# GpSimd converts each scatter's row numbers itself, one column at a time, and ten result buffers stand in place of six

## The chip, the cores and the metric

The kernel runs on one core of one Trainium2 chip. A core has five engines that run their own instruction streams and meet at semaphores: TensorE (PE in the profile, with its weight loads as PEld), VectorE (DVE), ScalarE (ACT), GpSimd (POOL) and SyncE (SP), which here only issues DMAs. The metric is device time in microseconds (us) for one execution.

## What is computed

One block of a model on x of shape (32, 128, 128), in float32: gated cross attention to a context of 120 tokens with 16 heads, and then a gated mixture of experts over 4096 tokens, of which each goes to the two best of eight experts.

```python
x = x + tanh(g_xattn[0]) * xattn(layernorm(x), ctx, ctx, Wq, ..., attn_mask)
x = x + tanh(g_ffn[0]) * ffn(layernorm(x), ...)

# ffn, with T = 4096 tokens, D = 128, FF = 512, 8 experts, top 2
scores = x_flat @ gate_w + gate_b
topk_vals, topk_idx = top_k(scores, 2)
combine_w = zeros((T, 8)).at[tok, topk_idx].add(softmax(topk_vals))
h = relu(einsum('td,edf->etf', x_flat, w1) + b1)
y = einsum('etf,efd->etd', h, w2) + b2
out = einsum('te,etd->td', combine_w, y)
```

## The kernel before

The 32 batches are eight groups of four. A *round* (`round_(k)`, k from 0 to 37, one such function for each engine) carries the attention of batch k, and beside it the small steps of the groups before: normalising, gate scores, and `route(F, part)`, which finds for group F the two experts of each token and the place of each copy of a token in a list sorted by expert.

The sorted list is the DRAM tensor `zs`. `scatter(F, part, parts)` on GpSimd writes it: eight indirect DMAs for a group, each of 128 rows of 132 floats, out of the tile `z2`. The row numbers are one column of `posu` (unsigned integers), which VectorE converts from `posf` (float32) for the whole group at line 1147.

The experts work on tiles of 256 rows of `zs` (`TS`; a half is 128 rows, `TH` = 2). There are two super-batches, `SB = (6, 2)`: 16 tiles from the first six groups and 23 from the rest, 39 in all. SP loads a tile's rows (`zin`) and its expert's weights (`wbuf`, four buffers, each freed by the result of an older tile). A half goes through these steps: TensorE transposes its rows (line 746) and VectorE copies them to `zT` (1221, 1225); TensorE makes half of the hidden units (line 718, into the PSUM banks T and U by turns) and ScalarE takes them through a ReLU into `H` (856); TensorE makes the result (line 740, into the banks S and O by turns); VectorE adds the bias into `yo` (1231); GpSimd scatters the 128 rows of `yo` to their tokens' places in the DRAM tensor `res` (`scatter_out`, line 970). The row numbers are a column of `dpos`, which VectorE makes from `dsum` and `own` for a whole tile (line 1218, written as unsigned integers). At the end `combine` reads `res` back as `yg` and adds it to x.

The order is fixed by hand. The tiles of the first super-batch begin in round 33, while the last two groups (F = 6 and 7) are still being routed; so the scatters of these two groups stand in GpSimd's queue between the scatters of results. `PLAN` deals out the halves to rounds 33 to 37, and what is left runs after the last round without anything beside it. GpSimd takes its queue strictly in order: a scatter that waits holds up all that stand behind it.

`yo` has `NYO` = 6 buffers of a tile, so 12 halves. VectorE waits ahead of line 1231 until the scatters of the tile six tiles ago have landed. `dpos`, `dsum` and `own` have `NDP = NYO + 4` buffers.

Of the kernel before, what the change touches and what calls it, by code (L numbers as in the profile page):

```python
# [9 lines left out]
ALU = mybir.AluOpType  # L10
# [34 lines left out]
SB0 = [sum(SB[:b]) for b in range(NB)]  # L45
LAST = [SB0[b] + SB[b] for b in range(NB)]
TS = 256
TH = TS // 128
# [17 lines left out]
NTAB = 13  # L66

ZW, Z_TOK, Z_EXP = D + 4, D, D + 1
NYO = 6
NDP = NYO + 4  # L70

TRASH = 2 + NDP * TS
# [153 lines left out]
def build(nc, x, ctx, mask, g_x, g_f, wq, bq, wk, bk, wv, bv, wo, bo, gate_w, gate_b, w1, b1, w2, b2,  # L226
          ident, sel, iota, hmask, out):
    with ExitStack() as es:
        def sb(name, shape, dt=F32):
            return es.enter_context(nc.sbuf_tensor(name, shape, dt))  # L230
# [4 lines left out]
        def sem(name):  # L235
            return es.enter_context(nc.semaphore(name))
# [58 lines left out]
        z2 = sb("z2", [128, 2, GB, ZW])  # L295
# [19 lines left out]
        idxf = sb("idxf", [128, GB, 2])  # L315
# [10 lines left out]
        posf = sb("posf", [128, NG, 2, GB])  # L326
        posu = sb("posu", [128, NG, 2, GB], U32)
# [21 lines left out]
        H = sb("H", [128, 2, NC, TS])  # L349
        yo = sb("yo", [128, NYO, TH, D])  # L350
        dpos = sb("dpos", [128, NDP, TH], U32)
        dsum = sb("dsum", [128, NDP, TH])
        own_i = sb("own_i", [128, NDP * TH], I32)
        own = sb("own", [128, NDP, TH])
# [60 lines left out]
        y_ready = sem("y_ready")  # L415
        yo_done = sem("yo_done")
        dsum_done = sem("dsum_done")
        y_out = [sem(f"y_out{r}") for r in range(NYO)]
        yg_in = [sem(f"yg_in{r}") for r in range(NYG)]
        comb_first = sem("comb_first")  # L420
# [497 lines left out]
        def _(pool):  # L918
# [22 lines left out]
            def residual_base(G):  # L941

                if G >= 1:
                    freed(pool, "PROJ", G - 1)
                nc.gpsimd.tensor_tensor(xb[:], group_x(G), bo_sb[:].unsqueeze(1).broadcast_to((128, GB, D)),
                                        ALU.add).then_inc(xb_done, 1)

            def scatter(F, part, parts):

                if part == 0:  # L950
                    if F == 0:
                        pool.wait_ge(zs_clear, 16)
                    pool.wait_ge(z2_done, F + 1)
                    pool.wait_ge(route_step, at(F, ROUTE, R_POS))
                for i in range(GB):
                    for k in range(2):
                        if (2 * i + k) * parts // (2 * GB) != part:
                            continue
                        nc.gpsimd.indirect_dma_start(  # L959
                            out=zs, out_offset=bass.IndirectOffsetOnAxis(ap=posu[:, F, k, i:i + 1], axis=0),  # L960
                            in_=z2[:, F % 2, i, :], in_offset=None).then_inc(scat[F % 2], 16)

            def scatter_out(b, i):

                q = rows_out(i)
                if q is None:
                    return
                n, h = N0[b] + q // TH, q % TH
                pool.wait_ge(yo_done, TH * N0[b] + q + 1)
                nc.gpsimd.indirect_dma_start(  # L970
                    out=res, out_offset=bass.IndirectOffsetOnAxis(ap=dpos[:, n % NDP, h:h + 1], axis=0),
                    in_=yo[:, n % NYO, h, :], in_offset=None).then_inc(y_out[n % NYO], 16)

# [62 lines left out]
        def _(dve):  # L1036
# [55 lines left out]
            def route(F, part):  # L1092

                count = [(0, 0, ROUTE_1, R_COUNT, R_COUNT, R_POS)[part]]

                def then(ins, needed=True):
                    count[0] += 1
                    ins.then_inc(route_step, 1)
                    if needed:
                        dve.wait_ge(route_step, at(F, ROUTE, count[0]))  # L1100

                if part == 0:
                    ready(dve, "GATE", F)
                    v.tensor_tensor(gs[:], bank("GATE", F)[:, 0:GB * NE].rearrange("p (i e) -> p i e", i=GB),
                                    bg_sb[:].unsqueeze(1).broadcast_to((128, GB, NE)),
                                    ALU.add).then_inc(e_free, 1)
                elif part == 1:
                    freed(dve, "GATE", F)
                    apart()
                    for i in range(GB):  # L1110
                        ins = v.max(top[:, i, :], gs[:, i, :])
                    then(ins)
                    apart()
                    for i in range(GB):
                        ins = v.max_index(idx[:, i, :], top[:, i, :], gs[:, i, :])
                    then(ins)
                    then(v.tensor_tensor(diff[:], top[:, :, 1], top[:, :, 0], ALU.subtract), False)
                    then(v.tensor_copy(idxf[:], idx[:, :, 0:2]))
                    assert count[0] == ROUTE_1
                elif part == 2:  # L1120
                    dve.wait_ge(route_step, at(F, ROUTE, ROUTE_1))
                    c0 = F * GB
                    for k in range(2):
                        ins = v.tensor_tensor(hot[:, F, k, :, :], iota_sb[:].unsqueeze(1).broadcast_to((128, GB, NE)),
                                              idxf[:, :, k].unsqueeze(2).broadcast_to((128, GB, NE)), ALU.is_equal)
                    then(ins)
                    then(v.tensor_tensor(Mh[:], hot[:, F, 0, :, :], hot[:, F, 1, :, :], ALU.add))
                    for i in range(GB):
                        then(v.tensor_tensor(CU[:, c0 + i + 1, :], CU[:, c0 + i, :].bitcast(F32),
                                             Mh[:, i, :].bitcast(F32), ALU.add))  # L1130
                    assert count[0] == R_COUNT
                elif part == 3:
                    ready(dve, "RANK", F)
                    ins = v.tensor_tensor(pe8[:], bank("RANK", F)[:, 0:GB * NE].rearrange("p (i e) -> p i e", i=GB),
                                          ebase[:].unsqueeze(1).broadcast_to((128, GB, NE)), ALU.add)
                    if F + 1 in LAST:
                        ins = v.tensor_scalar(tot[:], bank("RANK", F)[:, GB * NE:(GB + 1) * NE],
                                              float(1 - TS if F + 1 == LAST[0] else 0), None, ALU.add)
                    ins.then_inc(e_free, 1)
                elif part == 4:  # L1140
                    freed(dve, "RANK", F)
                    then(v.tensor_tensor(pm[:], hot[:, F, :, :, :], pe8[:].unsqueeze(1).broadcast_to((128, 2, GB, NE)), ALU.mult))
                    then(v.tensor_reduce(posf[:, F, :, :], pm[:], AX_X, ALU.add))
                    dve.wait_ge(z2_done, F + 1)
                    v.tensor_copy(z2[:, F % 2, :, Z_TOK], tokf[:, F * GB:(F + 1) * GB])
                    v.tensor_copy(z2[:, F % 2, :, Z_EXP], idxf[:, :, 0])
                    then(v.tensor_copy(posu[:, F, :, :], posf[:, F, :, :]), False)  # L1147
                    assert count[0] == R_POS
                else:
                    dve.wait_ge(ediff_done, F + 1)  # L1150
                    then(v.tensor_scalar(esum[:], ediff[:], 1.0, None, ALU.add))
                    then(v.reciprocal(prec[:], esum[:]))
                    then(v.tensor_scalar(pw[:, F, 0, :], prec[:], tf[:, 0:1], None, ALU.mult))
                    then(v.tensor_tensor(pw[:, F, 1, :], pw[:, F, 0, :], ediff[:], ALU.mult), False)
                    assert count[0] == ROUTE
# [49 lines left out]
            def y_step(b, i):  # L1205
# [5 lines left out]
                if rows:  # L1211
                    n, h = N0[b] + rows[-1] // TH, rows[-1] % TH
                    if rows[0] % TH == 0:
                        v.scalar_tensor_tensor(dsum[:, n % NDP, :], zin[:, n % NZ, :, Z_EXP], exf[:, b, n - N0[b]:n - N0[b] + 1],
                                               zin[:, n % NZ, :, Z_TOK], ALU.not_equal, ALU.add).then_inc(dsum_done, 1)
                    if h == TH - 1:
                        dve.wait_ge(dsum_done, n + 1)
                        v.tensor_tensor(dpos[:, n % NDP, :], dsum[:, n % NDP, :], own[:, n % NDP, :], ALU.max)
                    wait(dve, u_ready, TH * (n - 1))
                    if len(rows) == 2 and TH == 2:  # L1220
                        ins = v.tensor_copy(zT[:, n % 2, :], y[:, 2 * 128:4 * 128])
                    elif len(rows) == 2:
                        ins = v.tensor_copy(zT[:], y[:, 2 * 128:4 * 128].rearrange("p (h q) -> p h q", h=2))
                    else:
                        ins = v.tensor_copy(zT[:, n % 2, h * 128:(h + 1) * 128], y[:, 3 * 128:4 * 128])  # L1225
                    ins.then_inc(zt_done, 1)
# [181 lines left out]
```

## Time and profile before

| | us |
|---|---|
| median of 3 runs (lowest, highest) | 507.03 (505.88, 508.63) |
| the profiled execution | 508.27 |
| its span, first to last instruction | 506.5 |
| attention alone, up to round 32 | about 0 to 298 |
| tiles, and beside them the last routing | about 298 to 393 |
| tiles alone | about 393 to 483 |
| reading back, adding, storing | about 483 to 506.5 |

A timeline row has start, duration, engine, line, operation, tiles and shapes; in brackets stands how long the engine was idle before it and what the profile takes for the end of that wait. "remote" means an event that it can put to no engine. A matmul's start is when TensorE's queue recorded it, and its end is modelled; when its result was really there is seen from the engines that wait for it.

### The profile page before, as it was taken

The page shows a single profiled execution, that of the slowest core. Times are in us where ns is not written, and L with a number is a line of the kernel's source. Part 1 is how long each engine was busy: PE and PEld are TensorE (multiplying, and loading weights), DVE is VectorE, ACT ScalarE, POOL GpSimd, SP SyncE. Part 2 cuts the span into 40 slices and gives each one's busy share as a digit, 9 for nine tenths or more (in the row PEclk, how much of TensorE's full clock was granted, in tenths as well). Part 3 has the DMA queues.
Part 4 walks back from the last instruction along what each step waited for, and adds up shares of the span by engine and source line. Part 5 has one row for each costly group of instructions (what it writes and reads, how often), then busy time and mean ns, then how long its engine had stood idle before and what let it go on. Part 6 is the DMA issues. An engine that isn't in the chain of part 4 may idle for free.

```text
span 506.5 us, 12347 instructions
## 1 busy us (share of the span) xinstructions
PE 416.9 (82%) x4299; PEld 333.4 (66%) x4299; DVE 268.3 (53%) x1010; ACT 284.0 (56%) x848; POOL 271.0 (54%) x297
## 2 busy tenths in 40 slices
PE   0679889999899999998988759969389999999900
PEld 0455667667667767576756447859379899999800
DVE  1345657787677676776668534334122332333247
ACT  1277868778787777786857513323133444444334
POOL 8526319059398495783943602864735355554500
PEclk9979999999999999999999957997869999999965
DMA  3999997410000000000000071654537677777278
GB/s 80 235 360 410 413 387 189 84 50 14 23 12 26 22 12 23 13 15 27 13 28 14 32 229 42 204 164 146 165 104 245 192 223 228 247 215 245 91 229 279
DMA packets 48154, 72.55 MB, mean 143 GB/s; under 512 B 8053, under 2 KB 32637, under 8 KB 48093
## 3 DMA queue, kind: packets, MB, share of 16 engines
q1 hardware_dynamic: 43549, 62.32, 40.3%
q0 software_dynamic: 4544, 9.45, 5.3%
q8 instruction: 35, 0.57, 0.5%
q14 instruction: 26, 0.21, 0.1%
HBM read 41.83 MB, written 34.66 MB: 151 GB/s over the span
## 4 chain that ended last, share of the span: by engine, by line
PE 71%; issue 7%; DVE 6%; DMA 5%; SPq 3%; ACT 3%; another core or an unknown queue 3%; POOL 1%; DVEq 0%; POOLq 0%; ACTq 0%
PE T L718 7%; PE S L740 7%; PE S L624 6%; PE U L718 6%; PE O L740 6%; PE O L654 6%; PE O L664 6%; PE T L632 6%; PE S L614 5%; PE U L632 5%; ACT P L819 2%; DMA yg<-res 2%; DVE PT L1074 2%; PE E L688 2%
## 5 line engine op out<-in xcount | busy, mean ns | idle before, releaser
L819 ACT ACTIVATE P<-S,nmax 128x120 f32<-128x120 f32 x512 | 134.9, 419 | 6.7 <-DVE nmax L1068 5.3
L959 POOL DMA_INDIRECT zs<-z,posu x64 | 63.0, 984 | 98.0 <-DVE posu L1147 79.6
L970 POOL DMA_INDIRECT res<-yo,dpos x78 | 74.8, 959 | 68.6 <-DVE yo L1231 61.3
L1068 DVE TENSOR_REDUCE nmax<-S 128x4 f32<-128x480 f32 x128 | 75.2, 650 | 38.2 <-PE S L624 32.9
L856 ACT ACTIVATE H<-T,wbuf 128x256 f32<-128x256 f32 x78 | 32.7, 470 | 64.9 <-PE T L718 46.6
L826 ACT COPY PT<-U 120x512 f32<-120x512 f32 x64 | 39.6, 618 | 51.8 <-PE U L632 50.5
L614 PE MATMUL S<-mb_r,I_r 128*128 128x480 f32 x128 | 64.8, 510 | 2.1 <-ACT P L819 1.9
L856 ACT ACTIVATE H<-U,wbuf 128x256 f32<-128x256 f32 x78 | 32.7, 470 | 52.8 <-PE U L718 40.1
L938 POOL TENSOR_SCALAR Kb<-Kt,hm 128x480 f32<-128x480 f32 x32 | 46.9, 1478 | 18.5 <-ACT Kt L840 18.5
L928 POOL TENSOR_SCALAR z<-X,mv,rstd 128x128 f32<-128x128 f32 x64 | 50.0, 787 | 3.0 <-POOL rstd L923 2.7
L718 PE MATMUL T<-zT,wbuf 128*128 128x256 f32 x156 | 42.6, 397 | 10.6 <-DVE zT L1225 8.4
L1080 DVE RECIPROCAL orec<-O 128x128 f32<-128x128 f32 x32 | 30.6, 957 | 38.8 <-PE O L664 38.8
L632 PEld LDWEIGHTS U<-I,P 128*120 128x120 f32 x256 | 30.0, 141 | 24.2 <-issue 22.5
L664 PE MATMUL O<-PT,oneV 120*32 120x128 f32 x1024 | 40.8, 278 | 6.2 <-issue 6.1
L740 PEld LDWEIGHTS S<-wbuf,H 128*128 128x128 f32 x312 | 42.3, 199 | 5.1 <-issue 2.8
L740 PEld LDWEIGHTS O<-wbuf,H 128*128 128x128 f32 x312 | 41.7, 196 | 5.5 <-DVE yo L1231 1.8
L632 PE MATMUL T<-I,P 128*120 128x128 f32 x256 | 40.5, 282 | 5.8 <-DVE PT L1074 4.4
L740 PE MATMUL S<-wbuf,H 128*128 128x128 f32 x312 | 43.2, 283 | 2.1 <-issue 1.8
L654 PE MATMUL O<-PT,Vm 120*32 120x128 f32 x1024 | 35.7, 279 | 11.1 <-issue 11.1
L740 PE MATMUL O<-wbuf,H 128*128 128x128 f32 x312 | 42.2, 279 | 2.6 <-DVE yo L1231 1.4
L718 PE MATMUL U<-zT,wbuf 128*128 128x256 f32 x156 | 42.2, 394 | 0.0
L632 PE MATMUL U<-I,P 128*120 128x128 f32 x256 | 41.4, 286 | 0.0
(161 smaller groups left out, 653.0 us busy)
## 6 DMA issues: line engine op xcount, KB each, us to landing
wbuf<-wpk SPq DMA_DIRECT2D x39, 578.0 KB
zs<-zero SPq DMA_DIRECT2D x1, 17952.0 KB, 61.4
zin<-zs SPq DMA_DIRECT2D x39, 132.0 KB
yg<-res SPq DMA_DIRECT2D x16, 256.0 KB, 4.3
wpk<-in_w SPq DMA_DIRECT2D x1, 2048.0 KB, 56.9
wpk<-in_w SPq DMA_DIRECT2D x8, 256.0 KB, 8.0
out<-X SPq DMA_DIRECT2D x16, 128.0 KB, 3.7
ctx_sb<-in_ctx SPq DMA_DIRECT2D x1, 1440.0 KB, 17.8
```

Source lines behind the costliest of these rows:

```text
L614: mm(Sb[n % NHG][:, 0:HG * LK].rearrange("p (j k) -> p j k", j=HG), I_r[:], mb_r[:].unsqueeze(1).broadcast_to((128, HG, LK)), start=True, ...
L632: last = nc.tensor.transpose(t_bank(n)[0:LK, j * LQ:(j + 1) * LQ], P[:, n % 4, j, :], I[:])
L654: mm(Ob[32 * j:32 * j + 32, 0:LQ], Vm[:, G % 2, i * HG + j, 32 * g:32 * g + 32], PT[:, (NHG * k + g) % NPT, j * LQ:(j + 1) * LQ], start=(g ...
L664: last = mm(Ob[32 * j:32 * j + 32, LQ:2 * LQ], oneV[:, g, :], PT[:, (NHG * k + g) % NPT, j * LQ:(j + 1) * LQ], start=(g == 0), stop=(g == ...
L718: last = mm(u_bank(a)[:, c * TS:(c + 1) * TS], wbuf[:, n % NW, h * 128:(h + 1) * 128], zT[:, n % 2, :], start=True, stop=True)
L740: last = mm(y[:, 2 * 128:3 * 128], H[:, n % 2, c, h * 128:(h + 1) * 128], wbuf[:, n % NW, FF + c * D:FF + (c + 1) * D], start=(c == 0), st ...
L819: ins = nc.scalar.activation(P[:, n % 4, j, :], a[:, j * LK:(j + 1) * LK], ACT.Exp, bias=nmax[:, n % 4, j:j + 1])
L856: nc.scalar.activation(H[:, n % 2, h, :], u_bank(a)[:, c * TS:(c + 1) * TS], ACT.Relu, bias=wbuf[:, n % NW, W_B1 + h:W_B1 + h + 1]).then_i ...
L928: ins = nc.gpsimd.tensor_scalar(dst[:, i, :], batch_x(G, i), mv[:, i, 0:1], r[:, 1, i:i + 1], ALU.subtract, ALU.mult)
L959: nc.gpsimd.indirect_dma_start(out=zs, out_offset=bass.IndirectOffsetOnAxis(ap=posu[:, F, k, i:i + 1], axis=0), in_=z2[:, F % 2, i, :], in ...
L970: nc.gpsimd.indirect_dma_start(out=res, out_offset=bass.IndirectOffsetOnAxis(ap=dpos[:, n % NDP, h:h + 1], axis=0), in_=yo[:, n % NYO, h, ...
L1068: v.tensor_reduce(nmax[:, n % 4, :], Sb[n % NHG][:, 0:HG * LK].rearrange("p (j k) -> p j k", j=HG), AX_X, ALU.max, negate=True).then_inc(m ...
```

## The change

In `scatter`, for the groups of the second super-batch alone (F of 6 and 7), and in `scatter_out` for every half, GpSimd itself converts the 128 row numbers that the next scatter needs, one column, and waits on a new semaphore until that conversion is done; then it issues the scatter. VectorE no longer converts `posu` for those two groups, and writes its tile of row numbers as float32 (`dposf`) in place of integers, and raises a semaphore for it. `NYO` goes from 6 to 10, and with it `NDP` from 10 to 14 and the unused head of `res`.

```diff
-NYO = 6
+NYO = 10
 NDP = NYO + 4
...
+        dposf = sb("dposf", [128, NDP, TH])
...
+            def place():
+
+                places["done"] += 1
+                return places["done"]
+
             def scatter(F, part, parts):
...
+                        if F >= SB0[1]:
+                            nc.gpsimd.tensor_copy(posu[:, F, k, i:i + 1], posf[:, F, k, i:i + 1]).then_inc(place_done, 1)
+                            pool.wait_ge(place_done, place())
                         nc.gpsimd.indirect_dma_start(
                             out=zs, out_offset=bass.IndirectOffsetOnAxis(ap=posu[:, F, k, i:i + 1], axis=0),
...
                 pool.wait_ge(yo_done, TH * N0[b] + q + 1)
+                pool.wait_ge(dposf_done, n + 1)
+                nc.gpsimd.tensor_copy(dpos[:, n % NDP, h:h + 1], dposf[:, n % NDP, h:h + 1]).then_inc(place_done, 1)
+                pool.wait_ge(place_done, place())
                 nc.gpsimd.indirect_dma_start(
                     out=res, out_offset=bass.IndirectOffsetOnAxis(ap=dpos[:, n % NDP, h:h + 1], axis=0),
...
-                    v.tensor_copy(z2[:, F % 2, :, Z_EXP], idxf[:, :, 0])
-                    then(v.tensor_copy(posu[:, F, :, :], posf[:, F, :, :]), False)
+                    ins = v.tensor_copy(z2[:, F % 2, :, Z_EXP], idxf[:, :, 0])
+                    if F < SB0[1]:
+                        ins = v.tensor_copy(posu[:, F, :, :], posf[:, F, :, :])
+                    then(ins, False)
...
-                        v.tensor_tensor(dpos[:, n % NDP, :], dsum[:, n % NDP, :], own[:, n % NDP, :], ALU.max)
+                        v.tensor_tensor(dposf[:, n % NDP, :], dsum[:, n % NDP, :], own[:, n % NDP, :],
+                                        ALU.max).then_inc(dposf_done, 1)
```

GpSimd's queue before, from the scatters that follow the last normalising of `z2` (the scatters of group 6 and 7 stand between those of results; `x4` is four in a row):

```order
L970 DMA res<-yo,dpos 10754x128 [waits yo_done] x4
L959 DMA zs<-z,posu 34816x132 x2
L970 DMA res<-yo,dpos 10754x128 [waits yo_done] x4
L959 DMA zs<-z,posu 34816x132 x4
L970 DMA res<-yo,dpos 10754x128 [waits yo_done] x4
L959 DMA zs<-z,posu 34816x132 [waits route_step,z2_done]
L959 DMA zs<-z,posu 34816x132 x7
L970 DMA res<-yo,dpos 10754x128 [waits yo_done] x64
```

The same queue now, from the last result of the first four to the scatters of group 6 behind it:

```order
L984 CAST dpos<-dposf 128x1 [waits dposf_done,yo_done]
L986 DMA res<-yo,dpos 11778x128 [waits place_done]
L970 CAST posu<-posf 128x1
L972 DMA zs<-z,posu 34816x132 [waits place_done]
L970 CAST posu<-posf 128x1
```

Each of these 90 scatters, as of the four ahead of them, has a conversion and a wait in front of it, so 94 conversions in all; the order of the scatters is as it was. On VectorE, in the step of a tile in round 36, before:

```order
L1218 TENSOR_TENSOR dpos<-dsum,own 128x2 [waits dsum_done,y_ready]
L1225 COPY zT<-S 128x128 [waits u_ready]
L1231 TENSOR_TENSOR yo<-S,wbuf 128x128 [waits y_out1]
L1142 TENSOR_TENSOR pm<-hot,pe 128x64 [waits e_free]
L1143 TENSOR_REDUCE posf<-pm 128x8 [waits route_step]
L1145 COPY z<-tokf 128x4 [waits z2_done,route_step]
L1146 COPY z<-idxf 128x4
L1147 CAST posu<-posf 128x8
L1151 TENSOR_SCALAR esum<-ediff 128x4 [waits ediff_done]
```

and now:

```order
L1236 TENSOR_TENSOR dposf<-dsum,own 128x2 [waits dsum_done,y_ready]
L1244 COPY zT<-S 128x128 [waits u_ready]
L1250 TENSOR_TENSOR yo<-S,wbuf 128x128
L1158 TENSOR_TENSOR pm<-hot,pe 128x64 [waits e_free]
L1159 TENSOR_REDUCE posf<-pm 128x8 [waits route_step]
L1161 COPY z<-tokf 128x4 [waits z2_done,route_step]
L1162 COPY z<-idxf 128x4
L1169 TENSOR_SCALAR esum<-ediff 128x4 [waits ediff_done]
```

One conversion is gone there, and the wait for an old result's landing (`y_out1`) no longer stands ahead of this result: with ten buffers such waits begin four tiles later. TensorE's, ScalarE's and SP's queues are the same in both, but that SP waits for ten semaphores in place of six ahead of the first read of `res`.

## Rows read from the trace of the kernel before

**Rows 1.** The page, part 1: busy us, share of the span, instructions.
```profile
PE 416.9 (82%) x4299; PEld 333.4 (66%) x4299; DVE 268.3 (53%) x1010; ACT 284.0 (56%) x848; POOL 271.0 (54%) x297
```

**Rows 2.** Busy time (instructions) in two stretches: mixed stage, tiles alone.
```profile
358.00:370.00 12.00, 2.49 (x14) 1.79 (x13) 1.71 (x9) 1.68 (x4) 7.00 (x8) 0.77 0.34 106
396.00:480.00 84.00, 83.49 (x583) 78.80 (x583) 25.79 (x129) 37.87 (x91) 42.14 (x44) 1.00 0.67 205
```

**Rows 3.** Line 1231 in two stretches: length, busy (results), clock, DMA share, GB/s.
```profile
325.00:393.05 68.05, 7.34 (x26) 0.87 0.55 167
436.70:480.90 44.20, 7.34 (x26) 1.00 0.65 196
```

**Rows 4.** Chain of waits, 320 to 395 us: start, us, what.
```profile
325.20 2.12 PE E L688 x8
327.53 4.11 another core or an unknown queue
...
359.64 9.19 another core or an unknown queue
```

**Rows 5.** Timeline of POOL, first and last scatters of three runs without a pause.
```profile
321.69 1.09 POOL L970 DMA_INDIRECT res<-yo,dpos  x1 [0.18 <-issue]
...
329.41 0.96 POOL L970 DMA_INDIRECT res<-yo,dpos  x1 [0.30 <-issue]
332.56 0.96 POOL L970 DMA_INDIRECT res<-yo,dpos  x1 [2.19 <-DVE yo L1231]
...
341.39 0.96 POOL L970 DMA_INDIRECT res<-yo,dpos  x1 [0.30 <-issue]
...
351.88 0.96 POOL L959 DMA_INDIRECT zs<-z,posu  x1 [2.73 <-DVE pw L1154]
...
365.76 0.95 POOL L970 DMA_INDIRECT res<-yo,dpos  x1 [0.30 <-issue]
...
369.69 0.95 POOL L970 DMA_INDIRECT res<-yo,dpos  x1 [2.98 <-DVE yo L1231]
```

**Rows 6.** Timeline of the engines that wait for TensorE there.
```profile
331.67 0.22 DVE L1214 SCALAR_TENSOR_TENSOR dsum<-zin,exf 128x2 f32<-128x2 f32 x1 [4.13 <-remote]
...
344.07 0.22 DVE L1214 SCALAR_TENSOR_TENSOR dsum<-zin,exf 128x2 f32<-128x2 f32 x1 [5.40 <-PE S L746]
...
357.52 1.03 PE L718 MATMUL U<-zT,wbuf 128*128 128x256 f32 x4
...
368.86 0.16 DVE L1218 TENSOR_TENSOR dpos<-dsum,own 128x2 uint32<-128x2 f32 x1 [9.21 <-remote]
368.92 0.84 ACT L856 ACTIVATE H<-U,wbuf 128x256 f32<-128x256 f32 x2 [7.68 <-remote]
```

**Rows 7.** Timeline of POOL with the tiles alone: two scatters that follow each other.
```profile
408.77 0.96 POOL L970 DMA_INDIRECT res<-yo,dpos  x1 [0.97 <-DVE yo L1231]
410.58 0.96 POOL L970 DMA_INDIRECT res<-yo,dpos  x1 [0.84 <-DVE yo L1231]
```

**Rows 8.** Timeline, six scatters in a row beside attention: POOL's last, and who waits.
```profile
286.68 0.95 POOL L959 DMA_INDIRECT zs<-z,posu  x1 [0.31 <-issue]
...
289.21 0.96 DVE L1080 RECIPROCAL orec<-O 128x128 f32<-128x128 f32 x1 [5.50 <-PE O L664]
```

**Rows 9.** Prices: small operations on POOL (timeline, groups) and the DVE conversion (group).
```profile
315.87 0.95 POOL L970 DMA_INDIRECT res<-yo,dpos  x1 [0.32 <-issue]
...
316.89 0.19 POOL L921 TENSOR_TENSOR rstd<-mv,eps 128x4 f32<-128x4 f32 x1
...
318.39 3.13 POOL L928 TENSOR_SCALAR z<-X,mv,rstd 128x128 f32<-128x128 f32 x4 [0.18 <-POOL rstd L923]
...
L1147 DVE CAST posu<-posf 128x8 uint32<-128x8 f32 x8 | 1.3, 164 | 0.0
```

**Rows 10.** Chain of waits at the end of the tiles.
```profile
480.28 0.96 POOL res L970
...
481.55 2.22 DMA res<-yo,dpos
```

More of the change, by code:

```diff
@@ L417, in build @@
         dsum_done = sem("dsum_done")
+        place_done = sem("place_done")
+        dposf_done = sem("dposf_done")
         y_out = [sem(f"y_out{r}") for r in range(NYO)]
@@ L946, in residual_base @@
                                         ALU.add).then_inc(xb_done, 1)
+            places = {"done": 0}
+            def place():
+                places["done"] += 1
+                return places["done"]
             def scatter(F, part, parts):
```

## The prediction

> **What bounds the kernel now.** I read the engine shares first: TensorE is busy 82% of the span, no other engine over 56% (PEld is TensorE's own loading) [rows 1]. With the tiles alone TensorE is the bound and hardly ever idle, 83.49 of 84 us, at the full granted clock; from 358 to 370 us it is busy for 2.49 of 12 us, at a mean clock of 0.77 [rows 2]. So the question is what stops it there. The results give the size. Twenty-six of them take 44.20 us at the end of the kernel and 68.05 us between 325 and 393 us [rows 3]: the same work, 23.85 us longer. One step in it is other work, the gate scores of group 7, 2.12 us on the chain [rows 4]. That leaves **21.7 us** lost to waiting, and to products at the lower of TensorE's two clock levels after it idled (mean clock 0.87 against 1.00).
>
> Next the chain. Two of its longest pieces there are waits that end with an event the profile can't name, 4.11 and 9.19 us [rows 4]. The reader should look at who waits. A product into U is recorded at 357.52, and would be done at 358.55; ScalarE gets it at 368.92, VectorE the transpose ahead of it at 368.86 [rows 6]. So TensorE's results, or the word of them, come up to 10 us late, and two engines are let go together. The same happens at 331.67 and 344.07.
>
> Last, GpSimd's timeline. These waits lie over its three stretches of scatters without a pause: seven from 321.69 to 330.37, eight from 332.56 to 342.35, twelve from 351.88 to 366.71, on average 1.29, 1.26 and 1.26 us apart [rows 5]. Each time the others are let go only after the last of them: 1.30, 1.72 and 2.15 us after its end [rows 5, 6]. Six in a row beside attention do it too: VectorE waits 5.50 us for TensorE and gets on at 289.21, 1.58 us after the sixth ends [rows 8]. With the tiles alone the scatters follow each other by 1.81 us and more [rows 7], beside as much other traffic (196 GB/s against 167 [rows 3]), and TensorE doesn't stop. I read this as something the scatters fill faster than it empties. What it is the trace doesn't say. But it can be sized: a lone scatter lands 1.26 us after its issue ends (2.22 less 0.96 [rows 10]), so after seven, eight, twelve and six of them 0.04, 0.46, 0.89 and 0.32 us were left over, at most 0.08 a scatter. It would then empty at one scatter in 1.26 to 1.34 us.
>
> **The change part by part.** *On VectorE*: 2 conversions of 0.164 us are gone [rows 9]; the other 39 operations only change their output's type. VectorE isn't the bound there, so this is worth nothing.
>
> *On GpSimd*: 94 conversions, each with a wait for itself, all in front of scatters. Nothing like it is in the trace, so I bound its cost. A small operation starts 0.07 us after a scatter (316.82 to 316.89) and takes 0.19 for four columns of two inputs; a scatter starts 0.17 after an operation ends (321.52 to 321.69) and then takes 1.09 in place of 0.96 [rows 5, 9]. That makes 0.07 + 0.19 + 0.17 + 1.09 = 1.52 us from one scatter to the next. It would be 1.26, as now, if the 0.30 us ahead of each scatter hid the conversion; it would be 1.70 if the wait for its own semaphore cost another 0.18, the pause ahead of the first normalising, which waits in that way [rows 9]. One column of one input should be a little cheaper than 0.19, so I take **1.50**, nearest to the first sum.
>
> For an elementwise operation the Trainium skill (GPSIMD Engine Reference, Key points) says that VectorE is structurally about twice as fast, which speaks against moving this one. By it the conversion would take 2 x 0.164 = 0.33 us, an estimate, the spacing would be 1.66, GpSimd would end at 471.1, and the time would be 499 by the arithmetic of the second rival.
>
> *What the spacing does to the stall.* The stall is there at 1.26 and not at 1.81; 1.50 lies between, a little nearer to the bad end. I decide by the sizing above: at up to 1.34 a scatter, 1.50 leaves time to empty. Full relief is worth -21.7 us, none 0, and it can be a loss (third rival).
>
> *GpSimd's queue.* Relief makes GpSimd the next thing to look at. From 321.69 on it has 26 scatters up to the last of group 7, and 64 more of results: 90 x 1.50 = 135.0, so it ends at 456.7 if it never waits. TensorE's last result would come at 480.9 - 21.7 = 459.2 [rows 3]. So it just keeps up; the two are even at (459.2 - 321.7) / 90 = 1.53 us. At 1.60 it ends 6.5 us after the last result.
>
> *Ten buffers.* The last scatter of group 7 goes out at 321.69 + 26 x 1.50 = 360.7. Fourteen results have been scattered by then (two ahead of 321.69 and twelve since), while 26 are ready at 1.87 us each (the 32nd at 393.05 - 21.7 = 371.4). Twelve halves wait: six buffers hold just twelve, and VectorE would stop ahead of line 1231 with all that stands behind it, the copies to `zT` that TensorE needs. Ten hold twenty. So the buffers are worth nothing alone, and are the cover without which the relief would be given back. The tiles of the second super-batch need group 7's rows; these are out 10.7 us before the last result of the first.
>
> *At the end*: the last two scatters each gain a conversion, 0.24 us, and nothing hides it: now the last goes out 1.27 us behind the one before [rows 10]. That is +0.5.
>
> Sum, against the profiled execution's own 508.27 (span 506.5): 508.27 - 21.7 + 0.5 = 487.1. As 1.50 is close to the even point, I add 3, half of what 1.60 would cost: **490**. The profiled execution is 1.2 above the median of the runs, well inside what I can tell.
>
> **The rivals.** *First, nothing happens*: the scatters and the stall only coincide, or the conversion hides in the 0.30 us and the spacing stays. For it: the profile names no cause, and the heavy loads of weights run there too. Against: four stretches, four releases right after the last scatter, one of them (289 us) beside attention. It gives 508.27 + 0.5 = 508.8. The Trainium skill (SBUF — State Buffer, Who interferes with whom) says that PE and ACT never wait on anyone for their access to this memory; by that rule GpSimd's writing of descriptors can't be what holds TensorE, and this rival would be the likeliest. The rows show that TensorE's results are late, and not at which port.
>
> *Second, GpSimd becomes the bound*: the stall goes, but the spacing is 1.70. Then it ends at 321.7 + 153.0 = 474.7, 15.5 us after the last result: 487.1 + 15.5 = 502.6. It decides from 1.53 us on.
>
> *Third, slower*: what the scatters fill empties more slowly than 1.50, because under the stall it is the waiting engines that thin the traffic out. Then the stall stays, and as it ends only after the last scatter of a stretch, each stretch is longer: 0.24 x (7 + 8 + 12) = 6.5, with the end 508.27 + 6.5 + 0.5 = 515.3. It decides from a need over 1.50 a scatter. For it: 1.50 is nearer to 1.26 than to 1.81.
>
> **How the numbers follow.** The forecast, relief with GpSimd about level (485 to 497): 0.50. Relief given back in part by GpSimd (497 to 505.7): 0.15. Nothing (505.7 to 510.8): 0.13. Slower: 0.22. A measurement of this kernel tells about 0.5% from no change, 2.5 us. So faster 0.65, the same 0.13, slower 0.22. From 485 to 511 leaves out 0.03 below and about 0.16 above; forecasts of one sign hold most of the chance, but the range must reach over the no-change case.
>
> **What would show it.** Right: GpSimd's scatters 1.45 to 1.55 us apart from 321 us on; no wait over 2 us of VectorE or ScalarE between 325 and 375; TensorE's clock at full there; 26 results in some 47 us; GpSimd without idle time nearly to the end; the stall at 284 to 289 us still there, as group 5 isn't touched. Wrong: the same releases after GpSimd's last scatter with a wider spacing (third rival), or a last scatter many us behind the last result (second).

## The result, and the profile after

The changed kernel takes 504.15 us (median of 13 runs, 501.67 to 506.74) against 508.63 for the kernel before, run beside it: a ratio of 0.9906, with a 95% interval from 0.9881 to 0.9930. It is faster, but by 4.5 us and not by the forecast 18. Its profiled execution took 502.98 us, its span is 501.2, 5.3 less than before. The lines of the scatters are now 972 (`zs`) and 986 (`res`), those of the conversions 970 and 984, and the result that was line 1231 is line 1250.

First the results by stretch, in the view that groups line 1250 (the stretch, its length, busy time and number of results, granted clock, DMA share, GB/s):

```profile
325.00:386.90 61.90, 7.13 (x26) 0.94 0.61 185
430.50:474.80 44.30, 7.08 (x26) 1.00 0.65 195
```

The same 26 results took 68.05 us before [rows 3]. So 6.15 us of the 21.7 are gone, and the tiles alone run as they did (44.30 against 44.20). TensorE's busy time in the two stretches of [rows 2], the second one cut to the tiles alone (the columns after the clock are again DMA share and GB/s; before it PE, PEld, DVE, ACT, POOL):

```profile
358.00:370.00 12.00, 8.54 (x53) 6.86 (x52) 2.35 (x12) 3.36 (x8) 9.77 (x17) 1.00 0.54 169
396.00:470.00 74.00, 74.00 (x516) 69.88 (x516) 23.25 (x118) 33.03 (x80) 46.35 (x81) 1.00 0.73 220
```

In the stretch that was worst, 8.54 us of work in place of 2.49: better, still far from 12. GpSimd's timeline says what the change costs there:

```profile
325.00 0.19 POOL L984 CAST dpos<-dposf 128x1 uint32<-128x1 f32 x1
325.47 0.98 POOL L986 DMA_INDIRECT res<-yo,dpos  x1 [0.28 <-issue]
326.44 0.20 POOL L984 CAST dpos<-dposf 128x1 uint32<-128x1 f32 x1
326.93 0.98 POOL L986 DMA_INDIRECT res<-yo,dpos  x1 [0.28 <-POOL dpos L984]
```

From one scatter to the next it is 0.98 + 0.20 + 0.28 = 1.46 us. And this is what VectorE and ScalarE see of TensorE now, from the timeline:

```profile
358.36 0.16 DVE L1236 TENSOR_TENSOR dposf<-dsum,own 128x2 f32<-128x2 f32 x1 [2.68 <-PE O L749]
360.58 0.22 DVE L1232 SCALAR_TENSOR_TENSOR dsum<-zin,exf 128x2 f32<-128x2 f32 x1 [1.67 <-remote]
364.26 0.16 DVE L1236 TENSOR_TENSOR dposf<-dsum,own 128x2 f32<-128x2 f32 x1 [3.06 <-PE O L749]
367.19 0.22 DVE L1232 SCALAR_TENSOR_TENSOR dsum<-zin,exf 128x2 f32<-128x2 f32 x1 [2.38 <-remote]
...
359.09 0.84 ACT L859 ACTIVATE H<-U,wbuf 128x256 f32<-128x256 f32 x2 [2.98 <-remote]
362.03 0.84 ACT L859 ACTIVATE H<-T,wbuf 128x256 f32<-128x256 f32 x2 [2.10 <-remote]
```

The waits of 4 to 9 us [rows 6] are gone. In their place every step of this stretch is late by a little: results 2.3 to 3.6 us apart where 1.87 is the pace without scatters in a row. The stall changed its form and kept some seven tenths of its size.

### The profile page after: what moved, and what is told of

The parts are those of the page before. It is cut to its first block, busy times and chain, and to the rows that moved or that the text cites. A ratio compares the mean times of both kernels' runs of the same rounds, so it can differ in the third digit from the quotient of the medians.

```text
span 501.2 us, 12519 instructions
## 1 busy us (share of the span) xinstructions
PE 416.3 (83%) x4299; PEld 331.3 (66%) x4299; DVE 269.1 (54%) x1008; ACT 284.5 (57%) x848; POOL 291.6 (58%) x391
## 4 chain that ended last, share of the span: by engine, by line
PE 73%; issue 7%; DVE 5%; DMA 5%; ACT 3%; POOL 3%; SPq 2%; another core or an unknown queue 1%; DVEq 0%; ACTq 0%; POOLq 0%
PE T L721 7%; PE S L743 7%; PE U L721 7%; PE O L743 6%; PE S L627 6%; PE O L657 6%; PE O L667 6%; PE T L635 6%; PE S L617 5%; PE U L635 5%; DMA yg<-res 3%; ACT P L822 2%; DVE PT L1090 2%; PE E L676 2%; PE E L691 1%
## 5 line engine op out<-in xcount | busy, mean ns | idle before, releaser
L986 POOL DMA_INDIRECT res<-yo,dpos x78 | 76.4, 979 | 22.7 <-POOL dpos L984 16.1
```

Source lines behind the costliest of these rows:

```text
L986: nc.gpsimd.indirect_dma_start(out=res, out_offset=bass.IndirectOffsetOnAxis(ap=dpos[:, n % NDP, h:h + 1], axis=0), in_=yo[:, n % NYO, h, ...
```

## The experiments

The theory, once the trace after was read: what holds TensorE's results back is how near the scatters stand to each other, and 1.457 us is still too near. Rivals: the buffers or the conversions themselves bring the gain; the scatters only coincide with what sets the pace (the loads, the routing); not the scatters' spacing counts but the rows or bytes they move. Ratios below are to the kernel before, in brackets the 95% interval.

**The two halves of the change.** Ten buffers alone (`NYO = 10`, all else as before):

> The kernel before with ten buffers of results in place of six; conversions stay on VectorE. Theory A (the scatters' spacing sets how late TensorE's results come): spacing stays at 1.26 us where scatters are ready, so long waits of 5 to 10 us ending behind the last scatter of a stretch stay, and the time is within 0.5% of before; a later stall may even be longer, because more halves are ready at a time. Rival B (the buffers brought the 4.5 us): 0.990 of before.

Measured: 1.0005 [0.9982, 1.0029]; scatters at 1.26 us, and ScalarE waits 9.08 us until 370.08. Nothing. The conversions alone (`NYO = 6` in the changed kernel):

> The changed kernel with six buffers of results, conversions on GpSimd. Theory A: spacing 1.457 us, steps of some 3 us beside it; the six buffers fill only if the steps get ahead of GpSimd, which at 3 us they hardly do: 0.99 to 0.995 of before. Rival B (the buffers are what helps): 1.00 or above.

Measured: 0.9899 [0.9858, 0.9940], steps as in the changed kernel. The whole gain of the change is that of the conversions.

**The spacing.** GpSimd writes 90 spare columns, a tile `slack` that nothing reads, ahead of each conversion, for groups 6 and 7 and the first 32 results:

```
+                if b == 0 and q < 32:
+                    nc.gpsimd.memset(slack[:, 0:90], 0.0)
                 nc.gpsimd.tensor_copy(dpos[...], dposf[...])
```

> The same with 90 spare columns: scatters there some 1.65 us apart. A1 (threshold between 1.457 and 1.8): either like the wide one (0.965) or like the changed kernel (0.99). A2 (proportional): half way, 0.978. Rival C: as the changed kernel, 0.99.

Measured: 0.9836 [0.9798, 0.9874]. The scatters stand 1.57 us apart (GpSimd's timeline), and the results of the stretch where GpSimd never pauses come at full pace, eight in 14.90 us; where the spare columns end and GpSimd catches up at 1.45, the pace falls again, four in 11.60 (results by stretch):

```profile
349.60:364.50 14.90, 2.23 (x8) 1.00 0.59 182
...
393.00:404.60 11.60, 1.09 (x4) 1.00 0.60 194
```

```profile
357.39 0.98 POOL L974 DMA_INDIRECT zs<-z,posu  x1 [0.28 <-POOL posu L972]
358.37 0.20 POOL L971 MEMSET slack<- 128x90 f32 x1
358.49 0.20 POOL L972 CAST posu<-posf 128x1 uint32<-128x1 f32 x1
358.96 0.98 POOL L974 DMA_INDIRECT zs<-z,posu  x1 [0.28 <-POOL posu L972]
```

That decides for the spacing: only the spare columns were added, and the same execution shows it both ways. With 300 spare columns:

> The changed kernel with a write of 300 spare columns on GpSimd ahead of each conversion, for the scatters of groups 6 and 7 and the first 32 results, so that scatters there stand some 1.8 to 1.85 us apart in place of 1.457. Theory A1 (a threshold, only higher than predicted, below 1.8): the 26 results take about 48 us in place of 61.8, no wait for TensorE over 2 us, and the time is about 490 us, 0.965 of before. Theory A2 (results come later in proportion to the scatters' density): between, 0.97 to 0.98. Rival C (the scatters only coincide, and the loads or the routing beside them set the pace): steps stay at 3 us, 0.99 of before or above.

Measured: 0.9938 [0.9914, 0.9962], at 1.75 us. The results come 1.92 us apart while the scatters run (17 in 32.60 us), but the end of the super-batch gives it back: TensorE waits for weights, in the view of waits `PE T L722 <- DMA wbuf<-wpk: 8.4, 1, 8.4`. Why is told below. Behind it, where the spare columns end and GpSimd catches up at 1.45 us, the second super-batch's results take 87.3 us from the first to the last, against 81.8 in the changed kernel. A last point, between 1.48 and 1.57 (40 columns, with the two edits of the next part):

> The run with the weights loaded first, with 40 spare columns in place of 90: scatters from 310 us on about 1.53 us apart. The bound lies between 1.48 and 1.57. If it is below 1.53: as with 90 columns, 0.966 of before. If above: steps of 3 us, 0.98 to 0.99.

Measured: 0.9920 [0.9887, 0.9953]. Steps of 2.30 us: neither of the two that were expected. The time shows nothing of these shorter steps, as the first super-batch's 26 results take 61.50 us, against 61.90 in the changed kernel:

```profile
360.10:378.50 18.40, 2.24 (x8) 0.98 0.60 190
...
327.80:389.30 61.50, 7.33 (x26) 0.97 0.61 188
```

At 1.457 GpSimd runs out of work now and then (scatters 1.9 to 2.8 us apart at four places between 344 and 385 us), and behind such a gap the results come quicker; at 1.53 it never pauses between 327 and 391 us, and they are late all along. That the one makes up for the other is argued from these two timelines, not tested.

And a pause without the conversion and its wait, in the kernel before with ten buffers:

```
+                nc.gpsimd.memset(slack[:, q, :], 0.0)     # 280 columns
                 nc.gpsimd.indirect_dma_start(out=res, ...)
```

> The kernel before (whole conversions on VectorE) with ten buffers and one write of 280 spare columns ahead of each scatter of groups 6 and 7 and of the first 32 results: the pause without the conversion and without its wait. Theory A (the spacing alone counts, with a bound between 1.457 and 1.57 us): if the scatters come out 1.5 to 1.65 us apart, the results come 1.80 to 1.93 us apart through the stage and the time is that of the run at 1.57, 0.984 of before. Rival D (it is the wait on GpSimd's own semaphore, or the smaller work of VectorE, that lets TensorE's results through): long waits stay, 1.00 of before.

Measured: 0.9919 [0.9892, 0.9946], spacing 1.48 us, steps of 3.11. The pause does what the change does, without its conversions (timeline of GpSimd, then results by stretch):

```profile
336.84 0.97 POOL L975 DMA_INDIRECT res<-yo,dpos  x1 [0.17 <-issue]
337.80 0.36 POOL L974 MEMSET slack<- 128x280 uint8 x1
338.32 0.97 POOL L975 DMA_INDIRECT res<-yo,dpos  x1 [0.16 <-issue]
```

```profile
360.30:382.10 21.80, 1.97 (x7) 0.97 0.57 180
```

Together, the mean time from one result to the next where GpSimd scatters without a pause (length by number in the rows; 1.505 is a run below, with half the rows):

| scatters apart, us | 1.26 | 1.457 | 1.48 | 1.505 | 1.53 | 1.57 | 1.75 |
|---|---|---|---|---|---|---|---|
| results apart, us | waits of 5 to 10 | 3.13 | 3.11 | 2.27 to 2.50 | 2.30 | 1.86 | 1.92 |

**What is late next.** With 90 columns the fourth result from the end of the super-batch came 7.56 us after the one before it. The timeline of SyncE, TensorE and VectorE:

```profile
356.44 0.35 SPq L522 DMA_DIRECT2D wbuf<-wpk  x1
365.16 0.38 SPq L534 DMA_DIRECT2D zin<-zs  x1
366.53 0.14 SPq L522 DMA_DIRECT2D wbuf<-wpk  x1
...
370.23 1.63 PE L722 MATMUL T<-zT,wbuf 128*128 128x256 f32 x4 [4.22 <-DMA wbuf<-wpk]
...
373.61 0.29 DVE L1254 TENSOR_TENSOR yo<-S,wbuf 128x128 f32<-128x128 f32 x1 [7.26 <-issue]
```

SyncE's next row load belongs to the second super-batch and waits for group 7's last scatter (issued at 362.11); the first super-batch's last weights stand behind it, and TensorE waits 4.22 us for them. Two edits: the spare columns ahead of all results, and then the loads in another order.

```
-  if b + 1 < NB and ROUND_OF.get(...) > GB * (LAST[b + 1] + 1) + 1:
+  if b + 1 < NB and ROUND_OF.get(...) > GB * (LAST[b + 1] + 1) + 1 and i >= NTB[b] - 2:
       known = N0[b + 2]
```

> The run with 90 spare columns, and these ahead of all 78 results' scatters, so that they never stand nearer than 1.57 us. Theory A: the steps of 2.8 to 3.0 us between 393 and 410 us, where GpSimd catches up at 1.457, go back to 1.87, worth about 6 us on the run with 90 columns in the first stage alone: 0.972 of before. If they are due to the start of the second super-batch instead, nothing: 0.984.

> The one before this, and SyncE issues the last weights of the first super-batch ahead of the loads that wait for group 7's last scatter. The step of 7.56 us at the end of the first super-batch becomes 1.26 to 1.9 us, up to 5.7 us; part of it comes back if the first rows of the second super-batch then are late. Together 0.960 to 0.972 of before. If TensorE's wait of 4.2 us for these weights only covered another wait, 0.972.

Measured: 0.9733 [0.9689, 0.9777], and with the order 0.9655 [0.9616, 0.9693], 493.16 us. The view by stretch of the second one:

```profile
327.80:374.90 47.10, 7.13 (x26) 1.00 0.75 222
393.00:404.60 11.60, 1.68 (x6) 1.00 0.75 232
```

Twenty-six results in 47.10 us, clock at full, and six in place of four in the later stretch: the relief that had been forecast, to the microsecond. The order alone, in the changed kernel at 1.457 us:

> The changed kernel, scatters 1.457 us apart, with the last weights loaded ahead of group 7's rows and nothing else. Theory A (the order matters only once the results come in time): 0.985 to 0.992, as the changed kernel. Rival (the order of the loads alone brings what the run with spare columns and order brought): 0.97.

Measured: 0.9882 [0.9853, 0.9912]. Alone it brings nothing that can be told from the change itself.

**What of a scatter counts.** The kernel before, scattering half the rows, and half of each row:

```
-  ap=dpos[:, n % NDP, h:h + 1] ... in_=yo[:, n % NYO, h, :]
+  ap=dpos[0:64, n % NDP, h:h + 1] ... in_=yo[0:64, n % NYO, h, :]
```

> The kernel before, but every scatter writes only the rows of partitions 0 to 63; the other half of the rows is left out (a clearing of the results' memory at the start stands in for it). Theory R (what counts is rows, or the bytes in them, per time): 64 rows in each spacing of 0.8 to 1.26 us is 51 to 80 rows per us, less than the 128 in 1.57 us = 82 that brought no delay, against 128 in 1.48 us = 86 that did; so the steps are 1.80 to 1.93 us, no wait over 3 us, and the time is some 485 to 490 us. Theory I (what counts is how often GpSimd issues a scatter, or the time between two): spacing stays at 1.26 or falls, the long waits stay, and the time is that of before, 505 to 510 us.

> The kernel before, but every scatter writes the first half of each row, all 128 rows, into memory of its own; the other half is left out, and the loads read cleared memory. Spacing stays near 1.26 us. If bytes count: steps of 1.87 us, 485 to 490 us. If rows or issues count: long waits as before, 505 to 510 us.

Measured: 508.40 us and 511.20 us (one execution each), that is, as before. With half the rows a scatter takes 0.89 us, they stand 1.19 apart, and the longest wait is longer than any before:

```profile
365.25 0.89 POOL L977 DMA_INDIRECT res<-yo,dpos  x1 [0.30 <-issue]
366.44 0.89 POOL L977 DMA_INDIRECT res<-yo,dpos  x1 [0.30 <-issue]
...
370.19 0.84 ACT L861 ACTIVATE H<-T,wbuf 128x256 f32<-128x256 f32 x2 [11.27 <-remote]
```

With half the bytes the longest wait is 10.61 us (ScalarE). The 26 results take 68.40 and 68.90 us, where they took 68.05 before [rows 3] (results by stretch, half rows and half bytes):

```profile
325.50:393.90 68.40, 7.35 (x26) 0.88 0.47 143
327.20:396.10 68.90, 7.35 (x26) 0.88 0.48 147
```

So neither half the rows nor half the bytes brings relief, and how often a scatter is issued is what is left. Is it the time from issue to issue, or the pause between them? Half rows again, with the pause of the run at 1.57:

> The run with 90 spare columns ahead of all results, but every scatter writes only the rows of partitions 0 to 63 (the rest is left out, with the clearing of the results' memory). The scatter itself is then 0.89 us in place of 0.98, so that the spacing should be 0.89 + 0.59 = 1.48 us, with the same 0.59 us between the end of one scatter and the start of the next. Theory G (what counts is the time between scatters, or their share of GpSimd's time: 0.89 of 1.48 is 60%, as against 62% in the run at 1.57 and 66% at 1.48 with 0.51 us between them): steps of 1.80 to 1.93 us up to the end of the first super-batch. Theory S (what counts is the spacing from start to start, whatever is scattered): steps of about 3 us, as at 1.48 before.

Measured: 501.86 us; a scatter takes 0.92, so the spacing is 1.505 with the pause of 0.59. Steps of 2.50 us, which lie between those at 1.48 and at 1.53 with whole rows:

```profile
356.60:371.60 15.00, 1.67 (x6) 1.00 0.60 176
352.40:377.40 25.00, 3.06 (x11) 1.00 0.60 182
```

The pause as the measure falls, as a pause of 0.59 us with whole rows gave 1.86. The steps are not the 3 us of the other theory either. Over the longer of the two stretches they are 2.27 us, no more than at 1.53 with whole rows: they lie on the slope of spacings, but a small part of the rows in it is not excluded.

**The buffers, once the stall is gone.** The run with spare columns and order, with six:

> The run with the weights loaded first (0.966 of before), with six buffers of results in place of ten. If the buffers are the cover that the prediction took them for: VectorE waits ahead of its result from about 355 us on, with GpSimd twelve halves behind, for 5 to 10 us in all, 0.975 to 0.985 of before. If not: 0.966.

Measured: 0.9711 [0.9661, 0.9761]; this interval and that of ten overlap, so I can't tell them apart. The wait is there, 8.5 us in three pieces of VectorE's, up to 3.8, and TensorE stands still for 1.92 and 1.44 us of it. The first super-batch's 26 results take 50.70 us, against 47.10 with ten (one execution each):

```profile
368.47 0.29 DVE L1253 TENSOR_TENSOR yo<-S,wbuf 128x128 f32<-128x128 f32 x1 [3.79 <-DMA res<-yo,dpos]
...
374.97 0.29 DVE L1253 TENSOR_TENSOR yo<-S,wbuf 128x128 f32<-128x128 f32 x1 [2.91 <-DMA res<-yo,dpos]
```

```profile
324.80:375.50 50.70, 7.14 (x26) 1.00 0.71 212
```

The run after this one, with six buffers too, takes 50.50 us for its 26. So the buffers are worth some 3.5 us in the stretch. Most of that is not in the time, because GpSimd's queue ends the tiles: with ten its last scatter starts 4.40 us after the last result, with six 1.93.

**Nothing of the change, only the spacing.** The kernel before, six buffers, whole conversions on VectorE, with 385 spare columns ahead of each of these scatters and the order of the loads:

> The kernel before, conversions on VectorE and six buffers as they were; a write of 385 spare columns ahead of every scatter of groups 6 and 7 and of all results (eight spare pieces in turn), and the last weights loaded ahead of group 7's rows. By the pause of the run with 280 columns (1.48 us) the scatters should stand some 1.57 us apart. Theory A (only the spacing counts, and nothing of the change itself is needed): 26 results in 47 us, 0.965 to 0.972 of before. Rival (the conversions on GpSimd or the ten buffers do part of it): 0.98 or more.

Measured: 0.9660 [0.9640, 0.9680], 491.89 us, at 1.57 us:

```profile
355.81 0.97 POOL L972 DMA_INDIRECT zs<-z,posu  x1 [0.16 <-POOL slack L957]
356.77 0.43 POOL L957 MEMSET slack<- 128x385 f32 x1
357.37 0.97 POOL L972 DMA_INDIRECT zs<-z,posu  x1 [0.16 <-POOL slack L957]
```

**Beside attention.** Conversion and spare columns for all groups, then with 700 columns for group 5:

> The one before this, with conversion and spare columns ahead of the scatters of groups 0 to 5 too. Theory A: VectorE's wait of 5.5 us behind the six scatters of group 5 at 280 to 289 us goes, and with it up to 5 us; the fours in a row of the groups before may have cost something too. 0.950 to 0.960 of before. If attention can't take GpSimd's longer work (0.31 us a scatter ahead of the normalising), it is nothing or a loss.

> The run with conversion and spare columns in all groups, and 700 spare columns ahead of group 5's scatters, so that the six in a row beside attention stand 2.0 us or more apart. If attention needs a wider spacing than the tiles (at 1.57 VectorE still waits 4.30 us there): this wait goes under 2 us and the time falls by 2 to 4 us, to 0.955 of before. If the six are not what holds TensorE there: as the run before it, 0.962.

Measured: 0.9620 [0.9587, 0.9653] and 0.9633 [0.9589, 0.9677]. The first is the fastest version, though not by more than the intervals are wide. Its wait there fell only from 5.50 us [rows 8] to this:

```profile
289.63 0.96 DVE L1098 RECIPROCAL orec<-O 128x128 f32<-128x128 f32 x1 [4.30 <-remote]
```

With the six 2.08 us apart VectorE's longest wait there is 1.0 us, so the scatters' spacing bears on TensorE here too (one execution each); but the 2 to 4 us that I expected of it don't show in the time. Where they went I didn't follow.

## Why the prediction was wrong, step by step

**Where the time lies: right.** The 21.7 us of the stretch from 325 to 393 were put down to scatters in a row. With 1.57 us between them, and nothing else of the change, 0.966 of before is reached with the loads in order; the forecast 490 was 0.964 of its profiled execution. The forecast said 26 results in some 47 us: 47.10 in the run with spare columns and order. It took two things that the forecast didn't have, 1.57 us in place of 1.50 and the order of the loads.

**The conversion's price: right.** Forecast 1.50 us from scatter to scatter, measured 1.457. The parts were cheaper than I summed by 0.06: the scatter after a conversion takes 0.98, not 1.09, and the pause ahead of it 0.28, not 0.17, but the conversion follows the scatter before it at once. For the conversion of one column, 0.20 us is measured; the estimate of 0.33 that the prediction made by the Trainium skill (GPSIMD Engine Reference, Key points) was too high for this operation.

**"At up to 1.34 a scatter, 1.50 leaves time to empty": this step failed.** It is the term "full relief, -21.7", of which 6.15 us came, and what it hung on is the sizing at 1.26 to 1.34 us. The runs put the spacing that costs nothing between 1.53 and 1.57. I had sized it from when the waits ended, 1.30 to 2.15 us after the last scatter of each stretch, and taken that for the time in which all that was left over emptied. At 1.55 us a scatter, twelve of them 1.26 apart would leave 3.5 us, not 0.89; the end of the wait was no measure of it. What would have measured it, scatters at two spacings between 1.26 and 1.81, the trace of before didn't hold, and the bounds should have said so: with only the two ends known, 1.50 was nearer to the bad one, as the prediction wrote itself, and full relief was not the likeliest.

**Relief as a switch: wrong for the steps, nearly right for the stretch.** The prediction knew full relief, none, or a loss. Between 1.457 and 1.57 the steps where GpSimd never pauses fall from 3.13 over some 2.3 to 2.5 to 1.86; the change stopped at the beginning of this slope. The stretch as a whole hardly follows: 61.90 us at 1.457, 59.10 at 1.505 (half the rows), 61.50 at 1.53 with the loads in order, 47.10 at 1.57 with the same order. What the change gained, 6.15 us in the stretch, is long halts turned into a delay at every step.

**GpSimd's queue: right, but the change never came to it.** In the changed kernel the results are late themselves, and GpSimd's last scatter starts 1.58 us after the last result. In the run with spare columns and order it falls behind, at 1.57 us, as the even point of 1.53 says (90 times 0.04 us is 3.6): the last scatter starts 4.40 us after the last result, 2.8 later than with the change. The second rival's mechanism is there as soon as the stall is gone, and takes back a part. The last result and the last scatters, in the timeline, after the change and in that run:

```profile
474.72 0.29 DVE L1250 TENSOR_TENSOR yo<-O,wbuf 128x128 f32<-128x128 f32 x1 [0.60 <-PE O L743]
...
474.84 0.98 POOL L986 DMA_INDIRECT res<-yo,dpos  x1 [0.28 <-POOL dpos L984]
...
476.30 0.98 POOL L986 DMA_INDIRECT res<-yo,dpos  x1 [0.28 <-POOL dpos L984]
```

```profile
462.71 0.29 DVE L1253 TENSOR_TENSOR yo<-O,wbuf 128x128 f32<-128x128 f32 x1 [0.60 <-PE O L744]
...
467.11 0.99 POOL L989 DMA_INDIRECT res<-yo,dpos  x1 [0.28 <-POOL dpos L987]
```

**Ten buffers: the wait was right, "the relief would be given back" was not.** With six buffers the wait comes, 8.5 us in all, and costs some 3.5 of the 21 us of relief in the stretch. In the time it is hardly seen, as GpSimd's queue ends later than the results anyway.

**A step that wasn't there.** "The tiles of the second super-batch need group 7's rows; these are out 10.7 us before" looked at TensorE's need and not at SyncE's queue, where the last weights stand behind loads that wait for those rows. From 0.9733 to 0.9655 that is 4 us, hidden as long as TensorE is late anyway.

**At the end:** the last two scatters are 1.46 us apart, against 1.27 [rows 10], and nothing hides the conversion in front of the last; the forecast of 0.5 us is too small a thing for the times to tell.

**The rivals.** "Nothing happens" falls with the run at 1.57. By the Trainium skill (SBUF — State Buffer, Who interferes with whom) TensorE and ScalarE never wait on anyone at their ports to that memory; the runs show TensorE's results 3.1 us apart beside scatters 1.457 us apart and 1.86 beside scatters at 1.57, with only the spare columns added. Whether a port is in it no run here shows. "GpSimd becomes bound" didn't come with the change, but with the relief. The third rival had the cause, a need over 1.50 us, and the sign wrong: it took the stall to last through the longer stretches as before, and didn't see that scatters which stand a little farther apart hold back less.

## What to carry to other kernels

Where TensorE's results come late while GpSimd issues indirect DMAs one right after another, put a pause of a few tenths of a microsecond between these first: it is one line, and the steps between results tell whether their spacing is the cause and how much is enough. The time alone doesn't: at 1.75 us the results came at full pace, and what they then ran into left 0.9938. A resource that is known to be overrun at one rate and idle at another is known at two points only; a change that lands between them should be given all that lies between as its range, not the better end. When a stall goes, read what the queues hold behind every wait that it had hidden, those of the loads too.

## What the runs showed of the hardware that was not expected

A scatter of 64 rows takes 0.89 us against 0.96 for 128, and holds TensorE's results back just as long (68.40 us for the 26, 68.05 before); so do 128 rows of half the bytes (68.90). By these runs it is how often one is issued that counts, and whether the rows have a small part in it is open. What it is that fills, the trace doesn't name, and I didn't find it.

The spacing that does no harm depends on what runs beside: 1.57 us beside the tiles, more beside attention, where 1.57 left a wait of 4.30 us and 2.08 one of 1.0 at most (one execution each).

SyncE was late in one place as well. In the kernel before, its timeline shows the issue of a load at 0.35 us and 1.11 us from the weights to the rows ahead of the twelve scatters; late in these twelve 0.65 us, and 3.47 us from one to the other. The pair near their beginning (353.16 and 354.60) is 1.44 us apart, so that this is one instance and no rule:

```profile
345.44 0.35 SPq L518 DMA_DIRECT2D wbuf<-wpk  x1
346.55 0.38 SPq L530 DMA_DIRECT2D zin<-zs  x1
...
360.41 0.65 SPq L518 DMA_DIRECT2D wbuf<-wpk  x1
363.88 0.69 SPq L530 DMA_DIRECT2D zin<-zs  x1
```
